# An attention and six gated layers on one core: layer norms with tokens on partitions at both ends, and a written-out order for the last tiles

## The chip, the cores and the metric

One core of one Trainium2 chip runs the whole program. The metric is the device time of one execution in microseconds; for the kernel before it is the median of three runs, 1828.03 us (1827.76 to 1832.68). The engines are TensorE (PE, matmuls and transposes), VectorE (DVE), ScalarE (ACT), GpSimd (POOL) and SyncE (SP, which here issues every DMA).

## The reference

The input is x of 2 x 1024 tokens and 128 features. With LN for a layer norm without gain:

```
x = x + LN(linear_attention(LN(x)))          # 16 heads of 8
x = x + LN(stack(LN(x)))                     # 6 layers

linear_attention(x): Q, K = elu(x W + b) + 1;  V = x W + b
    out = Q (K^T V) / (Q sum(K) + 1e-6);  out Wo + bo
each layer of the stack, on x with half of the features shifted by one token:
    x += Wo . local_attention(rotary(l2norm(q)), rotary(l2norm(k)), v)   # 16 heads of 64, window 32
    x += W2 . (a * gelu(gate)) + b2,  [a, gate] = LN(x) W1 + b1          # 341 wide
```

## The kernel before

All tokens make 16 tiles of 128 and 4 chunks of 512 (TPC = 4 tiles to a chunk). Each engine has a queue of its own, written out in the source, and the engines meet at semaphores: a wait in a queue holds all that stands behind it. x lies with features on partitions nearly everywhere, so that a product can contract over features.

The program has three parts. The first is the linear attention with its two norms and the norm ahead of the stack. Its weights, biases and x come in by DMA; x is transposed so that features lie on partitions. A norm is done by `ln4(k)`, which has a part in each engine's queue: PE multiplies each chunk with the centring matrix (L823, the helper `mm`), ACT copies the centred chunk and squares it (L413, L414), PE sums the squares of all chunks into 16 columns, DVE adds epsilon to them (L600), POOL raises them to the power -0.5 (L305), PE spreads them over partitions by transposing a broadcast column (L826, the helper `tr`), and DVE multiplies (L604). The power is taken once for all four chunks. `ln4(0)` is the norm ahead of the attention, `ln4(1)` that behind it, `ln4(2)` that ahead of the stack, `ln4(3)` the very last. In the attention DVE's `qkv` evicts Q, K and V, ACT makes exponentials and relus (L566 to L573), POOL adds them (L379, L383), PE sums K^T V, and DVE makes block-diagonal matrices (L642, L643). The denominators are computed for every feature: one 128x512 product, addition, reciprocal (L655) and multiplication (L659) a chunk.

The second part is the loop. There are 96 tiles (6 layers of 16). `slot(s)`, again with a part in each queue, does the Q/K products of tile s, the transposes, scores and exponentials of tile s - 1, the probabilities of s - 2, the AV products, output projection and residual of s - 3 and s - 4, and a quarter of the gated layer of the chunk two back: centring, variance and spread, three gates, three values and the product down (k = s mod 4 says which quarter).

The third part is what is left of the loop when no new tile begins: slots 96 to 104 (SLOTS is 105), with the gaps that the missing tiles leave, then `ln4(3)` over the last four outputs, addition of the kept x1, transposes back to tokens on partitions, four ACT copies (L589) and four output DMAs. The last two of 24 chunks of the gated layer fall here.

The change touches these lines of the part before the loop and behind it in each queue; nothing of `slot` itself differs in slots 0 to 95.

## Time and profile before

| | |
|---|---|
| median of three runs | 1828.03 us |
| the profiled execution's own time | 1835.87 us |
| its span, first to last instruction | 1834.1 us |
| PE busy | 1655.8 us (90%) |
| DVE busy | 1333.4 us (73%) |
| ACT busy | 1136.5 us (62%) |
| POOL busy | 1062.2 us (58%) |
| mean granted TensorE clock | 0.96 of full speed |

A span is counted from the first to the last instruction of the trace. Busy times overlap each other, as each engine has its own queue. "Granted clock" is the share of TensorE's full 2.4 GHz that the chip let it run at; it has two levels, 1.2 and 2.4 GHz, so that a value between 0.5 and 1 is a mixture over the stretch. In the timeline and the groups, `out<-in` names what an instruction writes and reads, and the arrow at the end of a line says what ended the idle time of the engine ahead of it. "issue" is time in which the engine waited for nothing that the profile shows.

### The profile page before, as it was taken

To read this page: it belongs to the slowest core of one execution; us is meant where nothing else is said; L and a number is where in the kernel's file an instruction comes from. 1 tells how busy PE (TensorE), PEld (TensorE's weight loads), DVE (VectorE), ACT (ScalarE), POOL (GpSimd) and SP (SyncE) were. 2 spreads that over 40 slices of the span, in tenths; PEclk is the share of its full clock that TensorE was granted. 3 is DMA by queue.
4 is the path that set the end of the run, shared out by engine and by line. 5 is a ranking of instruction groups with operands and counts; after the bars stand their busy time and mean duration, and the time that the engine had idled before them with its cause. 6 is when DMAs were issued, how large, how long until landed. Compare 5 with 4: busy or idle time off the path is not lost.

```text
span 1834.1 us, 74352 instructions
## 1 busy us (share of the span) xinstructions
PE 1655.8 (90%) x33124; PEld 1306.0 (71%) x33124; DVE 1333.4 (73%) x1586; ACT 1136.5 (62%) x2212; POOL 1062.2 (58%) x917
## 2 busy tenths in 40 slices
PE   7667999999999999989999989999999999999976
PEld 5356777777777777777777777777777777777754
DVE  3547878877777877868777767778778777778732
ACT  3225676766676775766676666776776665775632
POOL 2346666666566666656666565766666656555500
PEclk8769999999999999999999999999999999999987
DMA  3004444344354344354344343444454343343320
GB/s 113 17 29 116 121 109 123 91 111 105 98 132 109 94 112 108 98 124 108 99 106 109 99 116 104 115 100 108 107 131 115 89 111 95 90 111 99 101 59 23
DMA packets 95438, 183.66 MB, mean 100 GB/s; under 512 B 10024, under 2 KB 29440, under 8 KB 95104
## 3 DMA queue, kind: packets, MB, share of 16 engines
q1 hardware_dynamic: 95120, 178.91, 38.5%
q8 instruction: 262, 4.29, 1.0%
q14 instruction: 56, 0.46, 0.1%
HBM read 126.45 MB, written 52.56 MB: 98 GB/s over the span
## 4 chain that ended last, share of the span: by engine, by line
PE 69%; issue 11%; ACT 9%; DVE 6%; POOL 4%; DMA 1%; POOLq 0%; DVEq 0%; SPq 0%; ACTq 0%
PE ps L823 52%; PE ps L826 17%; DVE rotB L689 3%; ACT sq L440 2%; ACT prob L467 2%; ACT gl L520 2%; ACT L515 1%; POOL rotA L348 1%; POOL rotA L329 1%; DMA v_keep<-Vs 1%; ACT L522 1%; DVE nrm L695 1%; DVE gl L758 1%; DVE mn L709 1%; POOL l_r L305 0%
## 5 line engine op out<-in xcount | busy, mean ns | idle before, releaser
L329 POOL TENSOR_TENSOR rotA<-rotA,rotB 128x1024 f32<-128x1024 f32 x192 | 456.3, 2377 | 348.4 <-DVE rotB L689 348.4
L348 POOL TENSOR_TENSOR rotA<-rotA,rinv 128x1024 f32<-128x1024 f32 x192 | 365.3, 1902 | 13.3
L823 PE MATMUL ps<-wqk,x_hl 128*128 128x512 f32 x1152 | 348.4, 439 | 21.3 <-DVE rotB L689 16.0
L685 DVE TENSOR_TENSOR rotA<-ps,rot_tab 128x1024 f32<-128x1024 f32 x192 | 234.5, 1221 | 126.1 <-ACT sq L440 124.7
L440 ACT ACTIVATE sq<-ps 128x1024 f32<-128x1024 f32 x192 | 197.1, 1026 | 192.7 <-PE ps L823 192.4
L695 DVE TENSOR_REDUCE nrm<-sq 128x16 f32<-128x1024 f32 x192 | 233.1, 1214 | 107.1 <-ACT sq L440 107.1
L823 PEld LDWEIGHTS ps<-wqk,x_hl 128*128 128x128 f32 x1152 | 215.1, 196 | 100.7 <-issue 43.4
L456 ACT ACTIVATE qT<-ps 128x512 f32<-128x512 f32 x192 | 114.8, 598 | 218.0 <-PE ps L826 218.0
L826 PE MATMUL ps<-mats,rotA 128*128 128x128 f32 x1552 | 213.0, 281 | 32.2 <-ACT kT L457 19.7
L689 DVE TENSOR_TENSOR rotB<-ps,rot_tab 128x1024 f32<-128x1024 f32 x192 | 232.9, 1213 | 0.0
L826 PEld LDWEIGHTS ps<-mats,rotA 128*128 128x128 f32 x1552 | 177.4, 144 | 65.2 <-issue 25.1
L826 PE MATMUL ps<-mats,prob 128*128 128x128 f32 x1536 | 207.6, 279 | 4.0 <-DVE prob L729 2.9
L823 PE MATMUL ps<-Vw,PT 64*32 64x64 f32 x12288 | 150.2, 226 | 54.4 <-issue 38.9
L823 PEld LDWEIGHTS ps<-oT,wo 128*128 128x128 f32 x1536 | 184.1, 194 | 15.1 <-issue 13.6
L823 PE MATMUL ps<-oT,wo 128*128 128x128 f32 x1536 | 191.0, 278 | 3.1 <-issue 2.0
L826 PEld LDWEIGHTS ps<-mats,prob 128*128 128x128 f32 x1536 | 174.0, 142 | 26.7 <-DVE prob L729 3.6
L823 PEld LDWEIGHTS ps<-Vw,PT 64*32 64x32 f32 x12288 | 129.7, 105 | 77.2 <-issue 50.3
L823 PEld LDWEIGHTS ps<-kT,qT 64*32 64x32 f32 x13184 | 136.5, 105 | 54.3 <-issue 54.3
L467 ACT ACTIVATE prob<-ps,mn 128x64 f32<-128x64 f32 x768 | 167.6, 340 | 6.8 <-DVE mn L709 6.6
L487 ACT ACTIVATE PT<-ps 128x1024 f32<-128x1024 f32 x96 | 98.3, 1024 | 110.6 <-PE ps L826 110.6
L823 PE MATMUL ps<-kT,qT 64*32 64x64 f32 (+1 forms) x13184 | 154.4, 221 | 11.2 <-issue 10.9
L823 PE MATMUL ps<-wv,x_hl 128*128 128x512 f32 x576 | 154.4, 404 | 0.0
(124 smaller groups left out, 2307.7 us busy)
## 6 DMA issues: line engine op xcount, KB each, us to landing
Vw<-v_keep SPq DMA_DIRECT2D x192, 512.0 KB, 6.7
v_keep<-Vs SPq DMA_DIRECT2D x96, 512.0 KB, 3.4
rot_tab<-in_c_rot SPq DMA_DIRECT2D x48, 128.0 KB, 6.4
w_raw<-in_c_wqk SPq DMA_DIRECT2D x11, 512.0 KB, 7.4
...
```

Source lines behind the costliest of these rows:

```text
L329: gp.tensor_tensor(rotA[:, h, :], rotA[:, h, :], rotB[:, h, :], ALU.add).then_inc(add_done[h], 1)
L348: gp.tensor_tensor(qk, qk, rinv[:, h, :].unsqueeze(2).broadcast_to([P, HEADS, HD]), ALU.mult).then_inc(scaled[h], 1)
L440: ac.activation(sq[:], ps[:, 0:2, :].rearrange("p a n -> p (a n)"), ACT.Square).then_inc(sq_done[h], 1)
L456: ac.activation(qT[:, 4 * h:4 * h + 4, :], ps[:, 4, :].rearrange("p (a n) -> p a n", a=4), ACT.Copy)
L467: ins = ac.activation(prob[:, g % 2, i, :], ps[:, 3, a * 64:a * 64 + 64], ACT.Exp, bias=mn[:, i:i + 1], scale=-1.0)
L487: ac.activation(PT[:].rearrange("p a n -> p (a n)"), ps[:, 4:6, :].rearrange("p a n -> p (a n)"), ACT.Copy).then_inc(pt_evac, 1)
L520: ac.activation(gl[0:FB, m, :], ps[0:FB, (6, 7, 5)[m], :], ACT.Gelu, bias=b1s[:, 1, m:m + 1]).then_inc(gelu_done, 1)
L685: ve.tensor_tensor(rotA[:, h, :].rearrange("p (a h d) -> p a h d", a=2, d=HD), qk, tab[:, 0, :].rearrange("p (a d) -> p a d", a=2).unsquee ...
L689: ve.tensor_tensor(rotB[:, h, :].rearrange("p (a h d) -> p a h d", a=2, d=HD), swapped, tab[:, 1, :].rearrange("p (a d) -> p a d", a=2).un ...
L695: ve.tensor_reduce(nrm[:, h, :], sq[:].rearrange("p (a d) -> p a d", d=HD), AX.X, ALU.add).then_inc(nrm_done[h], 1)
L823: return te.matmul(o, lhsT, rhs, start=start, stop=stop, **kw)
L826: return te.matmul(o, i, ident, start=True, stop=True, is_transpose=True)
```

## The change

The four norms outside the stack are computed with tokens on partitions. x arrives that way, so the transposes at the start go. DVE takes bn_stats and bn_aggr of each 128-wide row block (`statistics`), adds epsilon; POOL raises 4 columns of one chunk (`row_power`); DVE subtracts the mean and multiplies (`normalise`). There is a power for each of the 16 pairs of norm and chunk, in the sequence `order`. The normalised chunks are then transposed on PE and copied by ACT (`evac_normed`, `evac_x`).

In the attention, numerator and denominator are computed with tokens on partitions: 16 denominators a tile instead of 128, so that addition and reciprocal take 64 columns a chunk and the division multiplies with a broadcast. The quotient is transposed (`att_transposes`), copied by ACT (`evac_att`) and projected back to tokens on partitions, where the bias is added as a row. All four queues are interleaved by chunk. POOL's first tables and weight subtractions stand between the powers; five of the eight tables stand behind x_low of chunk 0. ACT's load of its function table moves to the head of its queue.

The loop runs over slots 0 to 95. What followed is replaced by a written-out sequence in each queue, from PE's `ffn_down` of chunk 21 on: the last two chunks (LATE and LAST, 22 and 23) use other PSUM banks and stand earlier in the queues, the product down is taken in three parts as the gated pieces come, and the final norm, its addition and the output DMA are done for each chunk as soon as its output exists. The addition writes the rows that the DMA takes, so that the last ACT copies go.

Cut to its core (eight leading blanks left out):

```diff
-SLOTS = 4 * (NC - 1) + 13
+LATE, LAST = NC - 2, NC - 1
...
+order = [(0, 0), (0, 1), (0, 2), (0, 3), (1, 0), (1, 1), (2, 0), (2, 1), (1, 2), (1, 3), (2, 2), (2, 3)]
+order += [(3, c) for c in range(CHUNKS)]
+
+def nth(k, c):
+
+    return order.index((k, c)) + 1
...
-    sp.dma_start(bo_c, bo.rearrange("(p a) -> p a", a=1)).then_inc(s_bias, 16)
+    sp.dma_start(bo_row, bo.partition_broadcast(P)).then_inc(s_bias, 16)
...
-            sp.wait_ge(l4_out, 3 * CHUNKS)
+            sp.wait_ge(la_x1, CHUNKS)
...
+    def row_power(k, c):
+        pool.wait_ge(row_eps, nth(k, c))
+        gp.tensor_tensor(row_r[:, TPC * c:TPC * c + TPC], row_ve[:, TPC * c:TPC * c + TPC], minus_half[:, 0:TPC],
+                         ALU.pow).then_inc(row_pow, 1)
...
     weights_low(0, 0, 0)
     weights_low(0, 0, 1)
+    table(0, 0)
+    row_power(1, 0)
     weights_low(0, 1, 0)
+    row_power(1, 1)
     weights_low(0, 1, 1)
-    ln4(1)
-    for j in range(TPB):
+    row_power(2, 0)
+    table(0, 1)
+    row_power(2, 1)
+    weights_low(0, 2, 0)
+    row_power(1, 2)
+    table(0, 2)
+    row_power(1, 3)
+    weights_low(0, 2, 1)
+    row_power(2, 2)
+    row_power(2, 3)
+    x_low(0)
+    for j in range(3, TPB):
         table(0, j)
-    weights_low(0, 2, 0)
-    weights_low(0, 2, 1)
-    ln4(2)
-    x_low(0)
     add(0, 0)
     newton_step(0)
-    for s in range(SLOTS):
+    for s in range(NT):
         slot(s)
-    ln4(3)
+    ln_pow(LATE)
+    row_power(3, 0)
+    row_power(3, 1)
+    ln_pow(LAST)
+    row_power(3, 2)
+    row_power(3, 3)
...
+    ac.preload_act_table_set("natural_log_exp_and_others")
+
+    def evac_normed(c):
+        act.wait_ge(nT_done, c + 1)
+        ac.activation(normedT[:, c], ps[:, 7, :], ACT.Copy).then_inc(nT_evac, 1)
...
+    def evac_att(c):
+        act.wait_ge(la_attT, c + 1)
+        if c >= 2:
+            act.wait_ge(la_y, c - 1)
+        ac.activation(attT[:, c % 2], ps[:, 4 + c % 2, :], ACT.Copy).then_inc(la_attT_evac, 1)
...
+    evac_normed(0)
+    evac_normed(1)
+    features(0)
+    evac_normed(2)
+    features(1)
+    evac_normed(3)
+    features(2)
+    features(3)
     weights_high(0, 0)
+    evac_att(0)
     weights_high(0, 1)
-    for c in range(CHUNKS):
-        act.wait_ge(la_y, c + 1)
-        ac.activation(ysb[:, c], ps[:, 4 + c % 2, :], ACT.Identity, bias=bo_c).then_inc(la_ysb, 1)
-    ln4(1)
+    evac_att(1)
     weights_high(0, 2)
-    ln4(2)
+    evac_att(2)
+    evac_att(3)
+    evac_x(0)
     x_high(0)
-    ac.preload_act_table_set("natural_log_exp_and_others")
-    for s in range(SLOTS):
+    for c in range(1, CHUNKS):
+        evac_x(c)
+    for s in range(NT):
         slot(s)
...
+    evac_t(NT - 1, 0)
+    copy_and_square(LATE, 0)
+    evac_t(NT - 1, 1)
+    exp_rest(NT - 2)
+    evac_o(NT - 3)
+    evac_p(NT - 2)
+    exp_bank(NT - 1)
+    exp_rest(NT - 1)
+    affine(LATE)
+    evac_p(NT - 1)
+    ac.preload_act_table_set("gelu_and_others")
+    evac_o(NT - 2)
+    last_gelu(LATE, (3, 1, 2))
+    evac_o(NT - 1)
+    copy_and_square(LAST, 6)
+    affine(LAST)
+    last_gelu(LAST, (3, 7, 2))
...
+    def statistics(k, c, src):
+
+        for i in range(TPC):
+            ins = ve.bn_stats(row_st[:, i, :], src[:, i])
+        ins.then_inc(row_stats, 1)
+        dve.wait_ge(row_stats, nth(k, c))
+        for i in range(TPC):
+            ins = ve.bn_aggr(row_mv[:, TPC * c + i, :], row_st[:, i, :])
+        ins.then_inc(row_means, 1)
+        dve.wait_ge(row_means, nth(k, c))
+        ve.tensor_scalar(row_ve[:, TPC * c:TPC * c + TPC], row_mv[:, TPC * c:TPC * c + TPC, 1], LN_EPS, None,
+                         ALU.add).then_inc(row_eps, 1)
+
+    def normalise(k, c, dst, src):
+
+        dve.wait_ge(row_pow, nth(k, c))
+        for i in range(TPC):
+            j = TPC * c + i
+            ins = ve.tensor_scalar(dst[:, i], src[:, i], row_mv[:, j, 0:1], row_r[:, j:j + 1], ALU.subtract, ALU.mult)
+        return ins
...
+    x_statistics(0)
+    x_statistics(1)
+    x_normalise(0)
     dve.wait_ge(wT_done, 1)
     ve.tensor_copy(wT, ps[:, 3, :].rearrange("p (a n) -> p a n", a=4)).then_inc(wT_copied, 1)
+    x_statistics(2)
+    x_normalise(1)
+    x_statistics(3)
+    x_normalise(2)
+    x_normalise(3)
...
+    def inverse_sums(c):
         dve.wait_ge(la_den, c + 1)
-        if c >= 2:
-            dve.wait_ge(la_att, c - 1)
-        ve.tensor_scalar(rden[:, c % 2], ps[:, 2 + c % 2, :], LA_EPS, None, ALU.add).then_inc(la_eps, 1)
+        ve.tensor_scalar(rec[:, c, 0:64], ps[:, 2 + c % 2, 0:64], LA_EPS, None, ALU.add).then_inc(la_eps, 1)
         dve.wait_ge(la_eps, c + 1)
-        ve.reciprocal(rden[:, c % 2], rden[:, c % 2]).then_inc(la_rden, 1)
+        ve.reciprocal(rec[:, c, 0:64], rec[:, c, 0:64]).then_inc(la_rden, 1)
+
+    def divide(c):
         dve.wait_ge(la_rden, c + 1)
-        if c >= 2:
-            dve.wait_ge(la_y, c - 1)
-        ve.tensor_tensor(att[:, c % 2], ps[:, c % 2, :], rden[:, c % 2], ALU.mult).then_inc(la_att, 1)
-    eps4(1)
-    for c in range(CHUNKS):
-        if c >= 2:
-            dve.wait_ge(la_x1, c - 1)
-        norm4(1, c, att[:, c % 2])
-        dve.wait_ge(l4_out, 4 + c + 1)
-        ve.tensor_tensor(x1_chunk(c), x1_chunk(c), att[:, c % 2], ALU.add).then_inc(la_x1, 1)
-    eps4(2)
-    for c in range(CHUNKS):
-        b, col = chunk_cols(c)
-        dve.wait_ge(l4_bc, 2 * CHUNKS + c + 1)
-        ve.tensor_tensor(xin[0:64, b, col:col + CH], ps[0:64, 4 + c, :], centred[0:64, c], ALU.mult)
-        ve.tensor_tensor(xin[64:P, b, col + 1:col + CH + 1], ps[64:P, 4 + c, :], centred[64:P, c],
-                         ALU.mult).then_inc(l4_out, 1)
+        dve.wait_ge(la_num, c + 1)
+        ve.tensor_tensor(normed[:, c].rearrange("p i (h d) -> p (i h) d", d=LA_HD),
+                         ps[:, c % 2, :].rearrange("p (a d) -> p a d", d=LA_HD),
+                         rec[:, c, 0:64].unsqueeze(2).broadcast_to([P, 64, LA_HD]), ALU.mult).then_inc(la_att, 1)
+
+    def y_statistics(c):
+        dve.wait_ge(la_y, c + 1)
+        ve.tensor_tensor(y_rows[:, c], ps[:, 6 + c % 2, :].rearrange("p (i f) -> p i f", i=4),
+                         bo_row.unsqueeze(1).broadcast_to([P, TPC, P]), ALU.add).then_inc(la_ysb, 1)
+        dve.wait_ge(la_ysb, c + 1)
+        statistics(1, c, y_rows[:, c])
+
+    def x1(c):
+        x1c = x1_chunk(c).rearrange("p (i f) -> p i f", i=4)
+        normalise(1, c, y_rows[:, c], y_rows[:, c]).then_inc(la_z, 1)
+        dve.wait_ge(la_z, c + 1)
+        ve.tensor_tensor(x1c, y_rows[:, c], x_rows[:, c], ALU.add).then_inc(la_x1, 1)
+        dve.wait_ge(la_x1, c + 1)
+        statistics(2, c, x1c)
+
+    def x1_normalise(c):
+        normalise(2, c, normed[:, c], x1_chunk(c).rearrange("p (i f) -> p i f", i=4)).then_inc(row_norm, 1)
+
+    qkv(0)
+    qkv(1)
+    qkv(2)
+    block_diagonal(0)
+    qkv(3)
+    inverse_sums(0)
+    divide(0)
+    block_diagonal(1)
+    inverse_sums(1)
+    divide(1)
+    y_statistics(0)
+    y_statistics(1)
+    inverse_sums(2)
+    divide(2)
+    x1(0)
+    x1(1)
+    inverse_sums(3)
+    divide(3)
+    x1_normalise(0)
+    x1_normalise(1)
+    y_statistics(2)
+    y_statistics(3)
+    x1(2)
+    x1(3)
+    x1_normalise(2)
+    x1_normalise(3)
...
+    subtract(NT - 2)
+    residual(NT - 4)
+    sums(NT - 3)
+    ffn_out(LATE - 1)
+    outputs(NT - 3)
+    last_eps(LATE, 0)
+    minima(NT - 1)
+    subtract(NT - 1)
+    sums(NT - 2)
+    residual(NT - 3)
+    last_mul(LATE, 0)
+    outputs(NT - 2)
+    sums(NT - 1)
+    final_statistics(0, 4)
+    outputs(NT - 1)
+    last_residual(NT - 2, 0)
+    final_statistics(1, 5)
+    last_gated(LATE, 0, (3, 1, 2))
+    last_residual(NT - 1, P)
+    last_gated(LATE, 1, (3, 1, 2))
+    last_gated(LATE, 2, (3, 1, 2))
+    final_normalise(0, 4)
+    last_eps(LAST, 6)
+    final_normalise(1, 5)
+    final_add(0)
+    last_mul(LAST, 6)
+    final_add(1)
+    last_out(LATE, 1)
+    final_statistics(2, 4)
+    last_gated(LAST, 0, (3, 7, 2))
+    final_normalise(2, 4)
+    last_gated(LAST, 1, (3, 7, 2))
+    final_add(2)
+    last_gated(LAST, 2, (3, 7, 2))
+    last_out(LAST, 6)
+    final_statistics(3, 5)
+    final_normalise(3, 5)
+    final_add(3)
...
+    def la_products(c):
+        pe.wait_ge(la_bd, c // CPB + 1)
+        pe.wait_ge(la_phiq, c + 1)
+        if c == 0:
+            pe.wait_ge(la_qexp, CHUNKS)
+            pe.wait_ge(la_v, CHUNKS)
+        if c >= 2:
+            pe.wait_ge(la_att, c - 1)
+        for i in range(4):
+            ins = mm(ps[:, 2 + c % 2, 16 * i:16 * i + 16], phiQ[:, c, i * P:(i + 1) * P], bd[:, c // CPB, P:P + 16])
+        ins.then_inc(la_den, 1)
+        for i in range(4):
+            ins = mm(ps[:, c % 2, i * P:(i + 1) * P], phiQ[:, c, i * P:(i + 1) * P], bd[:, c // CPB, 0:P])
+        ins.then_inc(la_num, 1)
...
+    normed_transposes(0)
+    normed_transposes(1)
+    la_qkv(0)
+    la_qkv(1)
+    sums(0)
+    normed_transposes(2)
+    la_qkv(2)
+    sums(1)
+    normed_transposes(3)
+    la_qkv(3)
+    sums(2)
+    la_products(0)
+    sums(3)
+    la_products(1)
+    att_transposes(0)
+    la_project(0)
+    att_transposes(1)
+    la_project(1)
+    la_products(2)
+    att_transposes(2)
+    la_products(3)
+    att_transposes(3)
+    la_project(2)
+    x1_transposes(0)
+    la_project(3)
+    x1_transposes(1)
+    x1_transposes(2)
+    x1_transposes(3)
...
+    ffn_down(LATE - 1, NT)
+    transposes(NT - 1, 0)
+    pe.wait_ge(xout_done, LATE)
+    pe.wait_ge(xmid_done, NT - 3)
+    av(NT - 3)
+    pe.wait_ge(prod_done[1], NT)
+    pe.wait_ge(sq_done[1], NT)
+    last_centre(LATE, 0)
+    transposes(NT - 1, 1)
+    out_transposes(NT - 3)
+    last_variance(LATE, 0)
+    scores(NT - 1)
+    prob_transposes(NT - 2)
+    project(NT - 3)
+    pe.wait_ge(xmid_done, NT - 2)
+    av(NT - 2)
+    last_spread(LATE, 0)
+    prob_transposes(NT - 1)
+    pe.wait_ge(aff_done, LATE + 1)
+    last_gate(1, 1)
+    out_transposes(NT - 2)
+    pe.wait_ge(o_evac, NT - 1)
+    av(NT - 1)
+    final_transposes(0, 4)
+    pe.wait_ge(sub_done, NT)
+    last_gate(2, 2)
+    last_gate(0, 3)
+    last_project(NT - 2, 0)
+    out_transposes(NT - 1)
+    final_transposes(1, 5)
+    last_value(LATE, 0, 1)
+    pe.wait_ge(xmid_done, NT - 1)
+    last_project(NT - 1, P)
+    last_value(LATE, 1, 2)
+    last_value(LATE, 2, 3)
+    pe.wait_ge(xmid_done, NT)
+    last_centre(LAST, 6)
+    last_down(LATE, 0, 1)
+    last_variance(LAST, 6)
+    last_down(LATE, 1, 1)
+    last_spread(LAST, 6)
+    last_down(LATE, 2, 1).then_inc(f_done, 1)
+    pe.wait_ge(aff_done, LAST + 1)
+    last_gate(1, 7)
+    last_gate(2, 2)
+    last_gate(0, 3)
+    pe.wait_ge(fin_norm, 1)
+    final_transposes(2, 4)
+    last_value(LAST, 0, 7)
+    last_value(LAST, 1, 2)
+    last_value(LAST, 2, 3)
+    for i in range(NB):
+        ins = last_down(LAST, i, 6)
+    ins.then_inc(f_done, 1)
+    pe.wait_ge(fin_norm, 2)
+    final_transposes(3, 5)
```

## Rows read from the trace of the kernel before

**Rows 1.** The page's chain that ended last: shares of the span by engine.

```profile
PE 69%; issue 11%; ACT 9%; DVE 6%; POOL 4%; DMA 1%; POOLq 0%; DVEq 0%; SPq 0%; ACTq 0%
```

**Rows 2.** Windows: length, busy time of each engine (instructions), granted clock, DMA share, GB/s.

```profile
0.00:112.85 112.85, 79.68 (x284) 54.15 (x284) 48.63 (x62) 31.23 (x50) 34.67 (x31) 0.75 0.19 60
...
112.85:1738.30 1625.45, 1507.88 (x32080) 1204.63 (x32080) 1256.85 (x1481) 1074.67 (x2110) 1018.05 (x881) 0.98 0.42 106
...
1738.30:1834.10 95.80, 68.28 (x763) 47.17 (x761) 27.90 (x44) 30.59 (x53) 9.51 (x6) 0.79 0.18 48
...
1738.30:1809.64 71.34, 52.81 (x691) 34.94 (x689) 22.56 (x35) 23.97 (x41) 6.61 (x5) 0.81 0.19 50
```

**Rows 3.** Timeline of the front: start, duration, engine, line, what; idle before, releaser.

```profile
4.35 1.11 PE L826 MATMUL ps<-mats,kT 128*128 128x128 f32 x4 [4.35 <-DMA mats<-in_c_mats]
...
6.09 2.85 PE L826 MATMUL ps<-mats,kT 128*128 128x128 f32 x12 [0.63 <-DMA kT<-in_L_attn_x]
...
8.73 1.06 PE L826 MATMUL ps<-mats,wo 128*128 128x128 f32 x4
...
24.00 2.91 POOL L305 TENSOR_TENSOR l_r<-l_ve,minus_half 128x16 f32<-128x16 f32 x1 [23.18 <-DVE l_ve L600]
...
26.97 3.67 PE L826 MATMUL ps<-mats,l_r 128*128 128x128 f32 x16 [3.33 <-POOL l_r L305]
```

**Rows 4.** Groups by shape, first 114 us: count, busy us, mean ns, idle before.

```profile
L655 DVE RECIPROCAL rotB<-rotB 128x512 f32<-128x512 f32 x4 | 13.4, 3353 | 0.1
...
L318 POOL TENSOR_TENSOR rot_tab<-rot_tab,scales 128x256 f32<-128x256 f32 x8 | 6.9, 894 | 0.0
...
L383 POOL TENSOR_TENSOR oT<-prob 128x512 f32<-128x512 f32 x4 | 5.2, 1296 | 3.1 <-ACT prob L573 3.1
...
L413 ACT ACTIVATE Vw<-ps 128x512 f32<-128x512 f32 x12 | 7.2, 599 | 22.2 <-PE ps L823 11.4 <-DVE gl L604 10.8
...
L631 DVE TENSOR_TENSOR qT<-ps,sq 128x512 f32<-128x512 f32 x4 | 2.8, 691 | 2.8 <-PE ps L823 2.8
...
L612 DVE CAST mask<-sq 128x128 bf16<-128x128 f32 x1 | 0.2, 227 | 0.5 <-DMA sq<-in_c_mask 0.5
```

**Rows 5.** Timeline of DVE's two block products, and of POOL at the second.

```profile
43.47 0.28 DVE L642 TENSOR_TENSOR sq<-ps,mats 128x128 f32<-128x128 f32 x1
...
43.67 0.28 DVE L643 TENSOR_SCALAR sq<-mats,ps 128x128 f32<-128x128 f32 x1
...
51.78 1.36 DVE L643 TENSOR_SCALAR sq<-mats,ps 128x128 f32<-128x128 f32 x1
...
51.79 2.49 POOL L312 TENSOR_TENSOR wqk<-wo,wqk 128x512 fp32r<-128x512 f32 x2
```

**Rows 6.** Timeline of the tail and the slot ahead of it.

```profile
1736.62 1.95 PE L823 MATMUL ps<-oT,wo 128*128 128x128 f32 x16
...
1740.49 0.25 DVE L723 RECIPROCAL rsum<-ssum 128x16 f32<-128x16 f32 x1
...
1742.76 1.49 PE L823 MATMUL ps<-Vw,PT 64*32 64x64 f32 x128 [0.73 <-DVE wo L772]
...
1744.17 1.09 PE L826 MATMUL ps<-mats,rotA 128*128 128x128 f32 x8
...
1753.23 1.02 POOL L353 TENSOR_TENSOR ln_r<-ln_ve,minus_half 128x4 f32<-128x4 f32 x1 [10.27 <-DVE ln_ve L747]
...
1788.27 1.10 PE L823 MATMUL ps<-xmid,mats 128*128 128x512 f32 x2 [1.70 <-DVE rot_tab L772]
...
1805.24 2.84 PE L823 MATMUL ps<-gl,w 114*128 114x512 f32 x6 [1.37 <-DVE gl L758]
...
1828.60 2.93 SPq L292 DMA_DIRECT2D out<-kT  x4
```

**Rows 7.** Windows of 5 us where the tail's clock falls.

```profile
1750.00:1755.00 5.00, 3.60 (x29) 3.06 (x27) 2.42 (x6) 3.19 (x11) 1.02 (x1) 1.00 0.93 209
...
1755.00:1760.00 5.00, 2.72 (x131) 2.48 (x132) 2.10 (x3) 1.33 (x2) 0.00 (x0) 0.58 0.74 212
```

More of the change, by code:

```diff
@@ L374, in slot @@
                     newton_step(s + 1)
-            ln4(0)
+            for c in range(CHUNKS):
+                row_power(0, c)
             for c in range(CHUNKS):
@@ new lines, in last_gelu @@
+            def last_gelu(c, banks):
+                act.wait_ge(f_done, c)
+                for i, m in enumerate((1, 2, 0)):
+                    act.wait_ge(g_done, NB * c + i + 1)
+                    ac.activation(gl[0:FB, m, :], ps[0:FB, banks[m], :], ACT.Gelu,
+                                  bias=b1s[:, 1, m:m + 1]).then_inc(gelu_done, 1)
+            evac_t(NT - 1, 0)
[3 more added lines that the diff above has]
+            evac_o(NT - 3)
@@ L615, in _ @@
             ve.memset(Vo[:, :, :, P:P + 2], 1.0)
-            eps4(0)
-            for c in range(CHUNKS):
-                norm4(0, c, normed[:, c])
             def qkv(c):
@@ L641, in block_diagonal @@
                 dve.wait_ge(la_sum, CPB * (b + 1))
[L642 to L649 removed]
+                ve.tensor_tensor(bd[:, b, 0:P], ps[:, 6 + b, 0:P], blocks, ALU.mult)
@@ L805, in slot, with final_statistics @@
                     minima(s - 1)
-            for s in range(SLOTS):
+            for s in range(NT):
                 slot(s)
-            eps4(3)
-            for c in range(CHUNKS):
-                norm4(3, c, normed[:, c])
-            dve.wait_ge(s_back, 16 * CHUNKS)
-            for c in range(CHUNKS):
-                dve.wait_ge(l4_out, 12 + c + 1)
-                ve.tensor_tensor(normed[:, c], normed[:, c], x1_back[:, c], ALU.add).then_inc(fin_add, 1)
+            def final_statistics(c, bank):
+                dve.wait_ge(fin_T, c + 1)
+                statistics(3, c, ps[:, bank, :].rearrange("p (i f) -> p i f", i=4))
@@ L870, in sums, with la_qkv @@
                 ins.then_inc(la_sum, 1)
-            for c in range(CHUNKS):
-                pe.wait_ge(l4_out, 4 if c else 2)
+            def la_qkv(c):
+                pe.wait_ge(wT_copied, 1)
+                pe.wait_ge(nT_evac, c + 1)
                 if c >= 2:
@@ new lines, in x1_transposes @@
+            def x1_transposes(c):
+                pe.wait_ge(row_norm, CHUNKS + c + 1)
+                if c >= 2:
+                    pe.wait_ge(xT_evac, c - 1)
+                for i in range(4):
+                    ins = tr(ps[:, 2 + c % 2, i * P:(i + 1) * P], normed[:, c, i, :])
+                ins.then_inc(x_T, 1)
+            normed_transposes(0)
[5 more added lines that the diff above has]
+            la_qkv(2)
@@ L1130, in _, with last_centre, last_variance, last_spread @@
                 ins.then_inc(fin_T, 1)
+            def last_centre(c, bank):
+                b, col = chunk_cols(c)
+                mm(ps[:, bank, :], centre, xmid[:, b, col:col + CH]).then_inc(cen_done, 1)
+            def last_variance(c, bank):
+                pe.wait_ge(lsq_done, c + 1)
+                for i in range(TPC):
+                    ins = mm(ps[:, bank, i:i + 1], ln_sqr[:, i * P:(i + 1) * P], ones_m[:, 0:1])
+                ins.then_inc(var_done, 1)
+            def last_spread(c, bank):
+                pe.wait_ge(pow_done, c + 1)
+                for i in range(TPC):
+                    ins = tr(ps[:, bank, i * P:(i + 1) * P], ln_r[:, i:i + 1].broadcast_to([P, P]))
+                ins.then_inc(bc_done, 1)
@@ new lines, in last_project @@
+            def last_project(g, at):
+                pe.wait_ge(o_evac, g + 1)
+                l = g // TILES
+                for a in range(PAIRS):
+                    ins = mm(ps[:, 0, at:at + P], wo[:, l % 2, a, :], oT[:, a, :], start=(a == 0), stop=(a == PAIRS - 1))
+                ins.then_inc(y_done, 1)
+            ffn_down(LATE - 1, NT)
[4 more added lines that the diff above has]
+            pe.wait_ge(prod_done[1], NT)
```

222 lines of the change are left out of this document (114 added, 108 removed).

## The prediction

> **What bounds the kernel now.** I read the page's chain first [rows 1]: PE carries most of it. The windows split the span [rows 2]: 112.85 us before the first Q/K product of the loop, 1625.45 us in which 96 tiles pass at a clock of 0.98, and 95.80 us from the last chunk-down product that both orders share (1738.30) to the end. The middle is not touched. At the ends PE's granted clock is 0.75 and 0.79, and DVE is busy for 48.6 of 112.9 and 27.9 of 95.8 us: chains of waits, not a full engine. The timelines show the chains. Each old norm ends in one 2.91 us power over all 16 columns and 3.67 us of broadcasts, with every chunk waiting for the last [rows 3]; three of these stand ahead of the loop and one behind it. The attention has four reciprocals of 3.35 us [rows 4], one behind the other.
>
> **Prices.** From the grouped rows [rows 4]: a 128x512 DVE operation that reads PSUM 0.69 us, an ACT copy of that size 0.60, a POOL table 0.86 (6.9 over 8). Two 128x128 DVE operations took 0.28 us each and started 0.20 apart [rows 5]. POOL's 128x4 power took 1.02 [rows 6], 1.25 with both hand-overs. At the high clock eight 128x128 transposes take 1.09, so four 0.55; one 128x512 product (two matmuls) took 1.10 and three in a row 2.84 [rows 6], so 0.86 for each that has another behind it; an output projection 1.95, an AV of 128 small matmuls 1.49 [rows 6]. At the low clock transposes and products take twice that.
>
> bn_stats and bn_aggr have no row. I take 0.20 us from start to start for a 128-wide bn_stats, as the nearest 128x128 rows, and 0.10 for a bn_aggr of 6. Ends: 0.13 (the 0.22 cast with its start-up hidden) and 0.84 (a quarter of the 3.35 reciprocal) for the first; nothing (hidden in the one ahead) and the 0.25 of a 16-wide reciprocal [rows 6] for the second. It can't be below nothing: it is new work, and what it replaces is counted on the old side. A chunk's statistics are then 4 x 0.20 + 4 x 0.10 + 0.16 + 0.14 for the two self-waits = 1.5 us; a normalisation of four columns 0.65 from SBUF, 0.85 from PSUM.
>
> **Front, step by step (times from the span's start).**
> 1. First norm. Chunk 0 lands at about 4.3, chunk 1 at 6.05 [rows 3]. DVE in its written order: statistics 0 to 5.8, statistics 1 to 7.55, normalise 0 to 8.2; the weights' copy waits for their transposes (9.7, as landing allowed before [rows 3]) and ends at 10.4; statistics 2, normalise 1, statistics 3, normalise 2: 14.7; normalise 3 waits for its power (15.3): 15.95; casts 0.45. I add 1.1 for collisions with POOL (below): 17.5, where DVE starts the first qkv. Before, the first norm's broadcasts only began at 26.97.
> 2. Features. This part gets worse per chunk: ACT copies normalised chunk 2 ahead of the features of chunk 1, PE transposes chunk 2 only behind the sums of chunk 0, and those want phiK 0. So a loop of four activations (2.5, a little over four copies), POOL 1.3, sums (eight matmuls) 1.05, transposes 0.55, copy 0.60 and hops closes twice, 6.2 each: chunk 0's relu at 18.35, chunk 2's at 30.8. Without that order ACT and DVE would pace it, as they did, at some 4 us a chunk. Chunk 2 and the Q half of chunk 3 take 4.6 (35.4), the first denominators come at 36.9.
> 3. First attention. Denominators of 64 columns: addition 0.2, reciprocal 0.55 (3.35 us for 512 and 0.25 for 16 give 0.0062 per column and 0.15 beside), 0.69 multiply, hops: 1.6 a chunk instead of 4.8. With the wait for the last sums, the second block matrix (0.4), the second products, transposes, an ACT copy and a projection, the first y is ready at 43.4.
> 4. From here DVE is the bound: four y additions with statistics (4 x 2.3), four x1 steps (normalise, add, statistics: 4 x 2.95), two more divisions (3.2), four last normalisations (2.6), 0.4 because projection 2 is queued on PE behind the transposes of chunk 3, which wait for its division, and 0.55 for the last power: 27.8, to 71.2. POOL's x_low of chunk 0 is queued behind the last row_power, and PE's first Q/K products behind the transposes of chunks 2 and 3 (0.9): 72.1.
> 5. Collisions in 4. A 0.28 us operation took 1.36 when a POOL subtraction ran beside it [rows 5]. In step 4 five places have a DVE normalise or SBUF addition starting while POOL holds a power, a table or a weight subtraction: up to 6.8; in step 1 up to 4. I take 4 and 1.1: about half, since the 1.02 us powers read so little that they may not block. First Q/K product at 76 against 112.85 [rows 2]: 36.9 gained.
>
> The Trainium skill, "SBUF — State Buffer", section "SBUF: two separate sides", says that a DVE operation with two SBUF inputs or in a two-port mode and a POOL instruction exclude each other for the whole of the first one. The row with 1.36 agrees; whether POOL's tiny power does it no row here shows. By that rule the sum would carry all the collisions, the third rival below; without it, none.
>
> Hidden: ACT's table load goes ahead of the first data; five tables on POOL behind x_low (4.3) lie beside tile 0's first Q/K products, its square and DVE's products, for which POOL isn't needed (4.3 if that cover were gone); the output bias comes as a broadcast row but is issued ahead of two like it, and the last of those sets the semaphore; SP's placement now waits for x1, which is earlier.
>
> **Tail (from 1738.30).** PE's own order, at the high clock, up to the last chunk's centring: down 2.6 (three products), seven lots of eight transposes 7.3, scores 2.1, three AV 4.5, three projections 5.85, centring 0.86, variance 0.95, spread 0.55, two final transposes 1.1, three gates and three values 5.2: 31.0; waits that stay are 1.3 (residual 93 behind the minima, subtraction and sums on DVE), 0.6 (affine), 1.4 (ACT's table load and oT 94), 0.5: 34.8, so 1773.1. It was 1788.27 [rows 6]: 15.1 gained. DVE's final statistics 0 wait for PE and hold up outputs 95 by 2.2, under two gates and a projection. The last chunk then has centre 0.9, copies 1.15, variance 0.95, addition and power 1.6, spread 0.6, multiply and affine 1.6, gates 2.6, transposes 0.55, values 2.6, DVE's interleaved final statistics 2 and products 3.4, down 0.9, output 1.5, hops: 18.9 where it took 21.4 (1788.27 to 1809.64 [rows 2, 6]). Behind it stands one chunk only: transposes 0.6, statistics 1.6, power 1.15, normalise 1.0, addition 0.75, the output's DMA 2.9, hops 0.4: 8.4 against 24.46 [rows 2]. End 1800.4, gain 33.7.
>
> The clock: after the first pauses of the old tail it fell from 1.00 to 0.58 [rows 7]. The new order pauses less, so I charge 4 us; ends 0 and 15 (half of the 29 us of PE work behind the first pause). Gain 29.7.
>
> **Sum.** 36.9 + 29.7 = 66.6 us off the span 1834.1. The profiled execution took 1835.87, 7.84 above the median of 1828.03, and I take the gain off both alike: 1769.3 for one like it, 1761.4 for the median.
>
> **Rivals.**
> - More: the collisions don't happen and the clock stays high: 36.9 + 5.1 + 33.7 = 75.7, 1752.3. For it: 128-wide operations and small powers; against it: the 1.36 us row.
> - Clock: the tail runs at 1.2 GHz once it has paused, 12 to 15 instead of 4: 1770.9. For it: the old tail's 0.58 and its mean of 0.79; against it: fewer pauses.
> - Lock: POOL's powers block as its subtractions do: 10.8 instead of 5.1, 1767.1.
> - The tail's order doesn't do what it says: the order of residuals, sums and minima on DVE sets the pace, the 15.1 go: 1776.5. Against it: DVE is at 22.56 of 71.34 us there [rows 2].
> - Slower than before: bn_stats is slow. Some 56 of the 64 lie on the path (48 ahead of the loop, 8 behind the last products). At 0.84 each they cost 36 more: gain 30.6, 1797.4. From 0.20 + 66.6 / 56 = 1.39 us each the kernel is slower; at 1.6, 1840. No row of 128 columns is near.
>
> **Chances.** Forecast 0.35 (its own range 1756 to 1767), more 0.23, clock 0.15, lock 0.14, order 0.06, slow statistics 0.07, of which 0.03 past the point. Below 1746 and above 1784 I leave under 2 in 10 (both unknown costs low at once; the slow statistics). A difference under 0.3% can't be told from none: faster 0.96, same 0.01, slower 0.03.
>
> **What would show it.** First Q/K product near 76 (72 without collisions, 80 with all; later than 90 with slow statistics); bn_stats rows near 0.2 to 0.3; DVE's normalise and x1 additions longer while POOL is busy; ACT idle ahead of the copies of normalised chunks 2 and 3; the first of the last chunk's centrings 35 us after the down product, 8 to 9 us from the last output step to the end; the middle unchanged at 1625. A middle that grows or shrinks by over 5 us would make the prediction wrong in a way that I have not costed.

## The result, and the profile after

The changed kernel took 1750.07 us (median of four runs, 1743.16 to 1751.98) where the kernel before took 1827.89 beside it: a ratio of 0.957, 95% interval 0.953 to 0.961. Forecast were 1761.4 us (1746 to 1784), so the direction and the range held, and 77.8 us went where 66.6 were forecast. The profiled execution took 1751.98 us.

In the page's chain PE's share is as it was, POOL's has gone from 4% to 1% and issue from 11% to 9% [rows 1]:

```profile
PE 69%; ACT 9%; issue 9%; DVE 7%; POOL 1%; DVEq 0%; POOLq 0%; ACTq 0%
```

The same windows as in [rows 2]: up to the first Q/K product, up to the down product of chunk 21, the rest; then the rest again in two parts, to the last chunk's centring and to its output.

```profile
0.00:76.91 76.91, 40.95 (x220) 33.93 (x221) 56.34 (x202) 22.28 (x35) 36.67 (x40) 0.84 0.28 89
76.91:1687.40 1610.49, 1499.99 (x32083) 1198.66 (x32081) 1254.83 (x1477) 1077.08 (x2113) 1020.71 (x883) 0.99 0.43 107
1687.40:1750.00 62.60, 45.45 (x706) 29.27 (x704) 35.54 (x91) 19.80 (x38) 9.84 (x8) 0.93 0.29 74
1687.40:1722.47 35.07, 30.04 (x660) 22.76 (x659) 18.28 (x43) 15.85 (x32) 6.81 (x5) 1.00 0.41 101
1722.47:1741.30 18.83, 14.37 (x43) 5.84 (x41) 13.76 (x35) 3.96 (x6) 2.02 (x2) 1.00 0.15 42
```

Against the kernel before, whose first Q/K product starts at 112.89 and whose down product of chunk 21 at 1738.41, the front is 36.0 us shorter, the tail 33.1, and the loop, whose instructions nobody touched, 15.0: 1610.5 instead of 1625.5. The tail's clock is now 0.93 instead of 0.79, and 1.00 up to the last output. These 84 us are between two profiled executions, of which that of before ran 8 us above its median.

The front after, from the timeline (start, duration, engine, line, what; idle before, releaser):

```profile
3.71 0.87 DVE L673 BATCH_NORM_STATS2 row_st<-kT 128x6 f32<-128x128 f32 x4 [2.83 <-DMA kT<-in_L_attn_x]
4.62 0.38 DVE L677 BATCH_NORM_AGGREGATE row_mv<-row_st 128x2 f32<-128x6 f32 x4
5.03 0.17 DVE L680 TENSOR_SCALAR row_ve<-row_mv 128x4 f32<-128x4 f32 x1
...
6.88 1.11 DVE L688 TENSOR_SCALAR rotA<-kT,row_mv,row_r 128x128 f32<-128x128 f32 x4
7.05 1.04 POOL L315 TENSOR_TENSOR row_r<-row_ve,minus_half 128x4 f32<-128x4 f32 x1 [0.68 <-DVE row_ve L680]
...
13.48 0.60 ACT L579 ACTIVATE Vw<-ps 128x512 f32<-128x512 f32 x1 [11.49 <-DMA sq<-in_L_attn_bv]
...
17.06 0.75 DVE L718 TENSOR_SCALAR xin<-ps,bqo 128x512 f32<-128x512 f32 x1 [0.83 <-PE ps L1023]
...
24.54 0.60 ACT L579 ACTIVATE Vw<-ps 128x512 f32<-128x512 f32 x1 [3.04 <-PE ps L1026]
...
30.31 0.60 ACT L579 ACTIVATE Vw<-ps 128x512 f32<-128x512 f32 x1 [3.04 <-PE ps L1026]
...
36.73 0.55 DVE L744 RECIPROCAL ln_sqr<-ln_sqr 128x64 f32<-128x64 f32 x1
...
43.12 0.69 DVE L755 TENSOR_TENSOR Vw<-ps,sq 128x512 f32<-128x512 f32 x1 [1.39 <-PE ps L1023]
...
48.76 1.27 POOL L323 TENSOR_TENSOR wqk<-wo,wqk 128x512 fp32r<-128x512 f32 x1
49.05 1.82 DVE L688 TENSOR_SCALAR Vw<-Vw,row_mv,row_r 128x128 f32<-128x128 f32 x4
...
71.52 4.58 DVE L688 TENSOR_SCALAR rotA<-xmid,row_mv,row_r 128x128 f32<-128x128 f32 x8
71.69 1.03 POOL L315 TENSOR_TENSOR row_r<-row_ve,minus_half 128x4 f32<-128x4 f32 x1 [2.23 <-DVE row_ve L680]
...
72.69 1.26 POOL L334 TENSOR_TENSOR x_hl<-xin,x_hl 128x512 fp32r<-128x512 f32 x1
73.92 3.45 POOL L329 TENSOR_TENSOR rot_tab<-rot_tab,scales 128x256 f32<-128x256 f32 x5
...
76.15 1.12 PE L1026 MATMUL ps<-mats,rotA 128*128 128x128 f32 x4 [2.35 <-DVE rotA L688]
```

Two groups by shape, from 3.6 to 4.7 and from 6.8 to 8.05 us (count, busy us, mean ns of one, idle before):

```profile
L673 DVE BATCH_NORM_STATS2 row_st<-kT 128x6 f32<-128x128 f32 x4 | 0.9, 280 | 2.8 <-DMA kT<-in_L_attn_x 2.8
L688 DVE TENSOR_SCALAR rotA<-kT,row_mv,row_r 128x128 f32<-128x128 f32 x4 | 1.1, 341 | 0.0
```

The three kinds of statistics take 0.87, 0.38 and 0.17 for a chunk; ACT waits 3.04 ahead of two of its copies; and the last eight normalise operations take 4.58, while POOL's x_low and five tables run, and PE's last transposes wait for them.

### The profile page after: what moved, and what is told of

Same layout as the page of the kernel before. It is cut to its first block, busy times and chain, and to the rows that moved or that the text cites. A ratio compares the mean times of both kernels' runs of the same rounds, so it can differ in the third digit from the quotient of the medians.

```text
span 1750.0 us, 74266 instructions
## 1 busy us (share of the span) xinstructions
PE 1586.4 (91%) x33004; PEld 1261.9 (72%) x33004; DVE 1346.7 (77%) x1770; ACT 1119.2 (64%) x2184; POOL 1067.2 (61%) x929
## 3 DMA queue, kind: packets, MB, share of 16 engines
q1 hardware_dynamic: 95120, 178.97, 40.3%
q8 instruction: 261, 4.28, 1.0%
## 4 chain that ended last, share of the span: by engine, by line
PE 69%; ACT 9%; issue 9%; DVE 7%; POOL 1%; DVEq 0%; POOLq 0%; ACTq 0%
PE ps L1023 53%; PE ps L1026 16%; DVE rotB L812 3%; ACT sq L456 3%; ACT prob L483 2%; ACT gl L536 2%; ACT L531 1%; DVE nrm L818 1%; ACT L538 1%; DVE mn L832 1%; POOL rotA L359 1%; DVE gl L881 0%; ACT xn L528 0%; POOL rotA L340 0%; DVE rotA L808 0%
## 5 line engine op out<-in xcount | busy, mean ns | idle before, releaser
L1023 PE MATMUL ps<-wqk,x_hl 128*128 128x512 f32 x1152 | 344.5, 434 | 22.5 <-DVE rotB L812 18.5
L1026 PE MATMUL ps<-mats,rotA 128*128 128x128 f32 x1584 | 219.1, 282 | 53.3 <-ACT kT L473 21.6
L1026 PEld LDWEIGHTS ps<-mats,rotA 128*128 128x128 f32 x1584 | 181.6, 144 | 86.4 <-issue 27.6
```

The costliest lines, as they stand in the source:

```text
L1023: return te.matmul(o, lhsT, rhs, start=start, stop=stop, **kw)
L1026: return te.matmul(o, i, ident, start=True, stop=True, is_transpose=True)
```

## The experiments

Below, the loop reaches from the first Q/K product to the down product of chunk 21, and the tail from there to the end. PE's instructions ahead of the loop are products and weight loads together: 568 before (284 and 284 in [rows 2]), 440 after (220 and 221 in the first row above, where one load counts to the next product). Where a ratio to the kernel before stands, the kernel ran several times beside it; the others had one run. The loop's issue waits are those ahead of PE's products, after the slash those of them ahead of the AV products; ahead of PE's transposes, which have a line of their own, stand another 2.9 to 7.0 us in each kernel.

| kernel | instructions ahead | first Q/K | loop | tail | issue waits in the loop: products / AV | time |
|---|---|---|---|---|---|---|
| before | 568 | 112.89 | 1625.5 | 95.7 | 55.9 / 38.9 | 1835.87 (profiled) |
| after | 440 | 76.91 | 1610.5 | 62.6 | 43.3 / 27.1 | 1751.98 (profiled) |
| e_after2 | 440 | 77.93 | 1610.8 | 62.5 | 41.0 / 24.3 | 0.9574 [0.9551, 0.9596] |
| e_tail | 568 | 109.51 | 1629.2 | 68.9 | 59.2 / 39.7 | 0.9894 [0.9856, 0.9932] |
| e_front | 440 | 78.90 | 1613.9 | 95.8 | 43.3 / 26.7 | 0.9751 [0.9709, 0.9793] |
| e_pad128 | 568 | 77.75 | 1628.2 | 65.6 | 57.4 / 40.7 | 1773.68 |
| e_oldpad128 | 696 | 113.21 | 1615.2 | 96.0 | 41.4 / 23.5 | 1826.17 |
| e_pad256 | 696 | 83.87 | 1613.8 | 63.2 | 41.6 / 24.5 | 1762.83 |
| e_pad64 | 504 | 78.85 | 1616.1 | 67.2 | 44.1 / 34.1 | 1764.13 |

**Each end alone.** e_tail is the front of before with the new tail, e_front the reverse.

```diff
 e_tail, against the kernel before
-            for s in range(SLOTS):
+            for s in range(NT):
                 slot(s)
-            ln4(3)
+            ln_pow(LATE)
+            row_power(3, 0)
...
 e_front, against the changed kernel
-            for s in range(NT):
+            for s in range(SLOTS):
                 slot(s)
-            ln_pow(LATE)
...
+            ln4(0)
```

> Old part ahead of the loop, new order behind it (the x1 rows that are added at the end still lie with features on partitions, so the sum that leaves isn't the reference's; the work is the same). My theory: from the product down of chunk 21 to the end 62 to 64 us as in the changed kernel (95.8 before), first Q/K product near 112.9, so 33 us off the median of before: about 1795. On the 15 us by which the loop itself was shorter in the changed kernel's profile there are three theories. Chance: PE's stalls between instructions differ from execution to execution, and this run's loop lies anywhere from 1600 to 1630. The front sets it: 1625 here, as before. The tail sets it: 1610 here, and the median falls to about 1785.

> New part ahead of the loop, old order and old norm behind it (the x1 rows that are added are laid out otherwise, so the sum that leaves isn't the reference's; the work is the same). My theory: first Q/K product at 76 to 77, the tail 95 to 97 us, so 36 us off the median of before: about 1792. The loop: chance says anywhere from 1600 to 1630; that the front sets it says 1610, and a median near 1780; that the tail sets it says 1625.

Beside a median of 1830.58 for the kernel before, e_tail took 1810.79 and e_front 1788.25: 19.8 and 42.3 us, 62 together, where both at once give 78 to 80. In the profiled executions the missing part is in two places, some 7 us in the loop and 6 in the tail. The loop got shorter with the new front alone (1613.9) and not with the new tail alone (1629.2): the gain in the loop goes with the front. And e_tail's own tail is 68.9, where 62 to 64 were expected and the changed kernel has 62.6, with its centring 40.9 us behind the down product instead of 35.07. The timeline of e_tail, PE:

```profile
1755.83 0.60 PE L969 MATMUL ps<-mats,prob 128*128 128x128 f32 x4
1761.53 1.11 PE L969 MATMUL ps<-mats,prob 128*128 128x128 f32 x4 [5.10 <-issue]
```

and its windows of 5 us there:

```profile
1755.00:1760.00 5.00, 1.44 (x50) 1.11 (x34) 3.20 (x4) 0.81 (x1) 0.00 (x0) 1.00 0.97 264
1760.00:1765.00 5.00, 3.47 (x10) 2.30 (x11) 0.00 (x0) 2.30 (x2) 0.00 (x0) 0.54 0.03 7
1765.00:1770.00 5.00, 3.89 (x137) 3.31 (x137) 0.00 (x0) 1.61 (x3) 0.00 (x0) 0.50 0.00 0
```

In the middle of eight transposes PE stood for 5.10 us and no semaphore held it, while the DMA engines were 0.97 busy (four loads of the kept x1 and two of kept values); the clock then was at its lower level for some 10 us. In the changed kernel PE's longest wait of this kind up to the last centring is 0.74.

**What shortened the loop.** The page's table of DMA queues, after:

```profile
q8 instruction: 261, 4.28, 1.0%
q14 instruction: 58, 0.48, 0.1%
```

4.28 MB in 261 packets are 16.4 KB each, and 4.76 MB over the page's 74,266 instructions 64 bytes each: instructions arrive by DMA, 256 to a packet. PE's stream in the loop is the same in both kernels, but it is shifted by 128 instructions, half a packet. So the theory: it is the place of the loop in the packets. Counted from the first product, 568 is 56 past a multiple of 256 and 440 is 184 past one. Where the packets really begin the trace doesn't show; "past a border" below means past such a multiple. To shift the loop I put one-column products, whose results nothing reads, ahead of it: 32 of them are 64 products and 64 loads in the trace.

```diff
 e_pad128, against the changed kernel (e_pad64: without the 16, e_pad256: 16, 16 and 32)
+            def pad(n, bank):
+                for _ in range(n):
+                    mm(ps[:, bank, 0:1], ident, ones_m[:, 0:1])
...
+            pad(8, 7)
...
             normed_transposes(0)
+            pad(8, 6)
...
             x1_transposes(1)
+            pad(16, 0)
```

```diff
 e_oldpad128, against the kernel before
             var4(k, 3)
+            if k < 3:
+                pe.wait_ge(wT_copied, 1)
+                pad(8, 3)
...
+        pad(8, 2)
         project_la(3)
```

> The changed kernel with 32 tiny products more on PE ahead of the loop (128x1 columns into a free bank, 128 PE instructions with their weight loads), put where PE waits. PE has 568 instructions ahead of the loop in the old front and 440 in the new one; the profile's instruction queue moves packets of 16 KB, which is 256 instructions if one takes 64 bytes. Theory of position: where those packets begin within the tiles decides PE's stalls that the profile calls issue, so with 568 instructions the loop (down of chunk 21 less first Q/K product) takes 1624 to 1630 as in both kernels with the old front, and PE's issue waits are 54 to 57 us. Rival, the front itself (its times, its DMAs): 1610 to 1616 and 42 to 43 us, as in the four kernels with the new front.

> The kernel before with the same 32 tiny products ahead of its loop, in PE's waits for the powers and a reciprocal: 696 instructions, which is 440 and 256. Theory of position: the loop takes 1610 to 1616 with 42 to 43 us of issue waits, though front and tail are the old ones, and the whole comes out some 14 us below the kernel before. Rival, the front itself: 1624 to 1630.

> The changed kernel with 16 tiny products more (504 instructions ahead of the loop). Theory of position: another loop time than 1610 to 1616, between the two known ones or outside them; it doesn't say which way. Rival: 1610 to 1616.

> The changed kernel with 128 one-column products (256 PE instructions with their weight loads) ahead of the loop, so 696 instead of 440. Theory that the place of the loop in PE's instruction stream counts, with a period of 256: loop back at 1609 to 1617 and PE's waits without a releaser at 39 to 44 us, as at 440 and as in the old front with 696; first Q/K product 78 to 81, time 1752 to 1764. Rival, that each product added ahead of the loop costs (128 instructions cost 17 us): loop 1640 to 1646, time 1784 to 1792.

Adding 128 instructions to the new front made the loop 17.7 us longer, adding 128 to the old one made it 10.3 shorter, and adding 256 to the new one left it within 3.3. At 56 past a border the loops are 1625.5, 1629.2 and 1628.2, and the issue waits ahead of products 55.9 to 59.2; at 184 past one, in six kernels with either front (e_chain, below, among them), 1610.5 to 1615.2 and 41.0 to 43.3. At 248 (e_pad64) the loop is 1616.1, just outside what the rival allowed, and the waits ahead of AV lie between, 34.1. The new tail follows too: 65.6 to 68.9 us in e_tail, e_pad128 and e_pad64, 62.5 to 63.7 at 184. That an instruction ahead of the loop costs by itself is ruled out by e_oldpad128, which runs more of them and ends earlier.

The expectations' figures for the issue waits are those of 130 to 1670 us, where e_pad128 has 56.0, e_oldpad128 39.4 (42 to 43 expected) and e_pad256 40.3. As a whole e_oldpad128 was 7 us below the kernel before (1833.22 beside it) instead of 14. e_pad256's first Q/K product came later than expected (83.87 for 78 to 81), 7 us behind the changed kernel's, and the time was still inside its expectation.

A second rival is the clock, 0.98 in the loop before and 0.99 after. The loops of e_pad128 and, in its own fence, e_front refute it for the place:

```profile
77.75:1705.99 1628.24, 1504.86 (x32083) 1202.38 (x32081) 1255.36 (x1477) 1076.81 (x2113) 1018.93 (x883) 0.99 0.43 106
```

```profile
78.90:1692.78 1613.88, 1504.95 (x32082) 1203.52 (x32081) 1255.05 (x1477) 1076.39 (x2113) 1019.48 (x883) 0.99 0.43 107
```

PE is busy alike and the clock is the same, and the loops are 14.4 us apart; 13.7 of them are issue waits, those ahead of transposes included.

Where the waits lie, the groups by shape show (the whole loop, in which each kernel has 11,904 AV products: count, busy us, mean ns, idle before and what ended it). Before, e_pad128, after and e_oldpad128, each in its own fence:

```profile
L823 PE MATMUL ps<-Vw,PT 64*32 64x64 f32 x11904 | 145.2, 225 | 51.9 <-issue 38.9 <-DVE gl L758 10.3
```

```profile
L1023 PE MATMUL ps<-Vw,PT 64*32 64x64 f32 x11904 | 144.9, 225 | 54.0 <-issue 40.7 <-DVE gl L881 10.5 <-DVE xn L876 0.3
```

```profile
L1023 PE MATMUL ps<-Vw,PT 64*32 64x64 f32 x11904 | 143.1, 225 | 40.7 <-issue 27.1 <-DVE gl L881 10.4 <-DVE xn L876 0.3
```

```profile
L823 PE MATMUL ps<-Vw,PT 64*32 64x64 f32 x11904 | 143.3, 226 | 36.9 <-issue 23.5 <-DVE gl L758 10.5
```

Of all PE's groups it is the AV products whose issue waits change with the place: 38.9 and 40.7 against 27.1 and 23.5 (the table has the others). An AV is 128 products and 128 loads in 1.49 us [rows 6], a whole packet's instructions, where the loop on average uses 40 a microsecond (64,164 in 1610.5). My reading is that PE outruns its supply there, and that it depends on the place of the border how much of it is at hand. Shown are the dependence on the place and the group that waits; that the packets arrive late was not tried by itself, nor why 56 is worse than 184. Density alone isn't it: the scores, 128 products in 1.48 us, wait 10.9 us in the loop of before, 13.0 in that of e_pad128, 12.0 in that of after and 13.6 in that of e_oldpad128. The longest such wait in the loop of before (4.05 us, ending at 180.26, with the DMA engines 0.42 busy) and that of 5.10 in e_tail's tail fall together with transfers; most of the shorter ones do not.

**Two expected terms of the front, taken away.** e_chain moves the transposes of normalised chunk 2 ahead of the first sums and those of chunk 3 ahead of the second, which breaks the loop of features; e_xT moves the last two chunks' x1 transposes and copies behind the first tile's Q/K products, which then wait for nothing of DVE.

```diff
 e_chain
-            sums(0)
             normed_transposes(2)
+            sums(0)
+            normed_transposes(3)
             la_qkv(2)
             sums(1)
-            normed_transposes(3)
```

```diff
 e_xT (ACT's evac_x likewise)
             x1_transposes(1)
-            x1_transposes(2)
-            x1_transposes(3)
...
                     qk(s, 0)
+                if s == 0:
+                    x1_transposes(2)
+                    x1_transposes(3)
```

> The changed kernel with the transposes of the normalised chunks 2 and 3 put on PE ahead of the attention's sums and of chunk 2's Q, K, V, so that ACT finds them done. My theory (the loop of features, sums, transposes and copy paces this part): ACT's waits of 3.0 us ahead of the copies of chunks 2 and 3 go, the first division comes 3 to 4.5 us earlier than at 36.5, and the first Q/K product at 72.5 to 74 instead of 76.9. Rival: DVE has the pace there already, nothing moves by more than 1 us.

> The changed kernel with the transposes of x1's chunks 2 and 3 on PE behind tile 0's first Q/K products, and their ACT copies behind that tile's square. My theory: DVE's last normalisation stands still beside POOL's x_low and five tables, PE waits 2.4 us for it, and this wait leaves the path: first Q/K product at about 74.0, when x_low is done, 2.9 us earlier than 76.9, and the second ones as much earlier. Rival: the wait comes back one step later, since DVE's products of tile 0 stand behind that normalisation anyway: the second Q/K products gain less than 1 us.

e_chain took 1751.73 (one run), no less than the changed kernel. Its first Q/K product came at 75.48, later than the 72.5 to 74 expected. ACT's copy of normalised chunk 2 now waits far less, in the timeline of e_chain:

```profile
20.40 1.09 POOL L391 TENSOR_TENSOR Vw<-xin 128x512 f32<-128x512 f32 x1 [4.48 <-ACT xin L587]
...
23.84 0.60 ACT L579 ACTIVATE Vw<-ps 128x512 f32<-128x512 f32 x1 [0.73 <-PE ps L1026]
```

0.73 instead of 3.04. Counted from POOL's first phiQ (20.40 here, 19.18 after) the first Q/K product came 55.1 us later instead of 57.7, so the loop of features had cost 2.6; e_chain's second chunk of x landed 1.2 later, which took half of it away. e_xT took 1758.26 (one run). From the start of x_low to the first Q/K product it needed 1.40 us instead of 4.22, as expected, but x_low itself began 1.7 later (the second chunk of x landed 0.9 later), and the second Q/K products gained 0.9, as the rival said. Then the step from the second half of the first tile's DVE work to that of the second's was 16.21 instead of 13.66, so that little was left.

**Both together.** e_best joins these with earlier tables and x_low on POOL and a wait for the biases behind ACT's first copies. It was run twice, the second time as e_best2 beside e_after2, the changed kernel once more.

```diff
 e_best, beside the two edits above
                 gp.tensor_tensor(phiK[:, c % 2], relu_k[:, c % 2], min_k[:, c % 2], ALU.add).then_inc(la_phik, 1)
+                if c < 3:
+                    table(0, c)
...
             row_power(1, 3)
+            x_low(0)
             row_power(2, 2)
...
-            act.wait_ge(s_bias, 64)
             evac_normed(0)
             evac_normed(1)
+            act.wait_ge(s_bias, 64)
```

> The changed kernel with what the runs pointed to: normalised chunks transposed ahead of the sums, x1's last two transposes behind tile 0's first products, ACT's wait for the biases behind its first two copies, x_low of chunk 0 ahead of the last two powers, the last weight subtraction behind them, three tables in the attention's gaps of POOL and two in slots 1 and 2 instead of beside DVE's last normalisation. Same number of PE instructions ahead of the loop. My theory: DVE sets the front, so what counts is tile 0's first DVE product: at 70 to 72 instead of 80.7, the second Q/K products at 73 to 75 instead of 83.2, loop and tail as they are, median 1740 to 1743. Rival: the moved tables and x_low collide with DVE's normalisations and give back half: 1745 to 1747.

> The changed kernel once more, unaltered, beside the combination e_best2 on the same chip. All theories: median 1743 to 1752, ratio to the kernel before 0.953 to 0.961; first Q/K product 76 to 77.5, loop (first Q/K product to the down product of chunk 21) 1610 to 1614, tail 62.6 to 64.

> The combination of the two reorderings once more, unaltered. That the front's gain of 8.5 us (second Q/K product 74.7 instead of 83.2) is partly kept: median 3 to 6 us below the changed kernel on this chip, intervals of the two ratios apart. That the first tiles give it back at the low clock (0.50 to 0.61 in 65 to 95 us instead of 0.65 to 0.84): within 2 us of it.

The ratios are 0.9515 [0.9464, 0.9565] and 0.9551 [0.9523, 0.9580], against 0.9568 and 0.9574 [0.9551, 0.9596] of the changed kernel; the medians are 1745.86 (1740 to 1743 expected, 1745 to 1747 by the rival) and 1750.61 against 1753.56 us. Both times it was lower, with intervals that overlap: that it is faster is not shown. The second Q/K products, the first tile's other half, start at 74.78 instead of 84.33 in e_after2, 9.5 us ahead; four sets later 7.1 of it are left (106.34 against 113.47), at the down product of chunk 21 only 4.05 (1684.70 against 1688.75). The windows of e_best2 and, behind them, e_after2:

```profile
65.00:80.00 15.00, 10.36 (x26) 7.05 (x26) 11.64 (x33) 4.42 (x6) 6.16 (x5) 0.50 0.09 36
80.00:85.00 5.00, 2.00 (x7) 1.05 (x6) 2.46 (x3) 2.03 (x4) 2.92 (x6) 0.84 0.27 107
85.00:90.00 5.00, 2.58 (x11) 2.21 (x12) 2.93 (x3) 1.46 (x3) 4.66 (x3) 0.50 0.00 0
```

```profile
65.00:80.00 15.00, 3.95 (x13) 3.17 (x14) 11.64 (x44) 2.89 (x5) 10.09 (x11) 0.56 0.09 36
80.00:85.00 5.00, 1.40 (x4) 0.73 (x4) 3.17 (x3) 1.02 (x1) 0.74 (x1) 0.84 0.00 0
85.00:90.00 5.00, 3.71 (x12) 2.62 (x10) 1.95 (x4) 2.25 (x3) 1.64 (x1) 0.77 0.01 3
```

e_best2 does its first tiles' products with the clock at its lower level (0.50 in the first and third window); e_after2 has fewer of them there. That the clock is what takes the 5.5 us back was not tried by itself.

## Why the prediction was right, and where it was wrong

**The front, forecast 36.9, came to 36.0**, and its marks were met: first qkv on DVE at 17.06 (17.5), first inverse sums at 36.47 (36.9), first y addition at 43.12 (43.4), first Q/K product at 76.91 (76). That it came so near is in part luck: under the sum some terms were off in ways that nearly cancelled.
- The statistics of a chunk, forecast 1.5 with nothing to go by but 128x128 rows, took 1.49 (3.71 to 5.20). The rival of slow statistics is refuted: a bn_stats lasts 0.28 us and four take 0.87, so that they start 0.20 apart, as taken, where 1.39 was the point.
- The normalisation of four columns was mis-sized: 1.11 us from SBUF for 0.65, 0.34 for each operation, started 0.26 apart; 1.37 from PSUM in the tail for 0.85. The 0.65 was too low by the prediction's own price too: four operations of 0.28 that start 0.20 apart are 0.88. In step 4 that made an x1 step 3.27 (49.05 to 53.03, less what the subtraction added) for 2.95 and each last normalisation 1.11 for 0.65: 3.1 us more. Against it stand 0.6 of collisions and the two waits of 0.4 and 0.55, which came to some 0.2 together, and 0.8 less for y additions and divisions.
- The collisions, forecast 4 and 1.1, happened in step 4 and not in step 1. The power did not lengthen a normalise that ran beside it (1.11 at 6.88, with the power from 7.05), so the rival that powers lock is refuted as far as these rows go: each power started behind the normalise it met. A subtraction did (1.82 at 49.05), and x_low with the tables did (4.58 at 71.52, of which 2.2 is more than two normalisations). With 0.5 in a pair that takes 2.85 at 57.74, that is 3.4 of the 4. (The marks for none and all of the collisions, 72 and 80, should have been 71 and 82 by the sum's own 5.1 and 10.8.) The Trainium skill, "SBUF — State Buffer", section "SBUF: two separate sides", bars a POOL instruction and a DVE operation that has two SBUF inputs or runs in a two-port mode from the shared pair of ports for the whole of the one that starts first; the subtractions agree, the powers beside the normalise show no such lengthening.
- The loop of features was read rightly from the order: ACT idles 3.04 us ahead of both copies, a turn is 5.8 us for the forecast 6.2, and e_chain, which breaks it, gets 2.6 us back.
- One wait was not foreseen: ACT's first copy waited for the biases until 13.48, where e_best2, which has that wait behind the copies, does it at 10.76. PE's first Q, K, V products wait for that copy, and DVE stood 0.83 us for them ahead of 17.06; of the 1.1 charged there for collisions, which didn't come, this took most.

**The tail, forecast 29.7, came to 33.1.** Its three parts were forecast as 34.8, 18.9 and 8.4 and took 35.07, 18.83 and 8.70. The term that failed is the 4 us for the clock: it stayed at 1.00 up to the last output. So one half of the first rival ("the clock stays high") was right and its other half ("the collisions don't happen") was wrong, and the rivals of the clock and of an order that does nothing are refuted here. But e_tail shows that the charge was no empty fear: one pause of 5.10 us brought the lower level, and the tail took 6.3 us more.

**The middle failed**: "The middle is not touched" was the step, and no term stood for it. The same instructions took 15.0 us less. The prediction named such a change as what it had not costed; the padded kernels show the larger part of it, the place of PE's instructions in the stream: PE's issue waits in the loop fell by 9.7, from 59.2 to 49.5, those ahead of AV alone by 11.8 (38.9 to 27.1). PE was also busy 7.9 less, and other waits were some 2 us longer; the busy time doesn't go with the place (1506.7 in e_oldpad128, 1504.9 in e_pad128), and its cause is open. A row of before could have warned: issue has 11% of the chain [rows 1], and the waits it stands for sit in a group that no edit reached.

**In sum** 36.0 + 15.0 + 33.1 = 84.1 us of the profiled spans, where 66.6 were forecast: 15.0 more from the middle and 3.4 from the tail, less 0.9 of the front. The median of 1750.07 lies next to the rival "more" (1752.3) by chance: the collisions that it left out were there, and the middle, which it left alone, took their place.
